# MoE normalisation moved to ScalarE, router and weight work shifted by one expert, first two gates spread by TensorE, tree tails placed behind the step's products

## The diff under test

- MoE stages: `xn` is made by ScalarE (`x * rstd + shift`) where VectorE made it (`(x - mean) * rstd`), except for the first two batches of the first stage; GpSimd makes the extra `shift`. In the first batch of the second MoE stage the router, statistics and normalisation steps stand one expert later. The high and low parts of the weights for later stages also move on by one slot.
- First batch: the rows of gates 1 and 2 no longer come back from DRAM. VectorE repeats each selected weight 128 times along a row (`repeats`), TensorE transposes that (`spread`), ScalarE copies the result to `avT` and `att`. The second piece of the `up` weights is split in two for VectorE's subtraction.
- TensorE's wait at the end of attention for the shared bank moves into the second MoE stage, ahead of its third expert.
- Tree stages: the outer products of a step (`tree_out`) are issued ahead of the transposes of that step. In the last tree the copy of `yT`, the additions and the last normalisation change places.

```diff
--- before.py
+++ after.py
@@ -164,6 +164,8 @@
         UP_A, UP_B = slice(0, 4 * P), slice(4 * P, NX * 2 * P)
+        UP_B1, UP_C = slice(4 * P, 8 * P), slice(8 * P, NX * 2 * P)
         ident = sb("ident_s", [P, P])
@@ -229,6 +231,9 @@
+        repeats = lgT, ck_x
+        first_gates = avT[:], att[:].rearrange("p t h e -> p (t h e)")
         tout_hi, tout_lo = (t[:, 0:4, :].rearrange("p a (c d) -> p (a c) d", c=4) for t in (QS, KS))
@@ -276,7 +281,7 @@
                 "moe": ("gate_ps", "up_ps", "silu", "sg", "h", "h_hi", "h_lo", "down", "lg_ps",
-                        "r_exp_in", "r_exp", "r_chain", "ghl", "ghl_ps", "gT"),
+                        "r_exp_in", "r_exp", "r_chain", "ghl", "ghl_ps", "gT", "repeated", "spread_ps", "spread"),
                 "attn": ("w_ps", "prep_ps", "q_hi", "q_lo", "k_hi", "k_lo", "rope_cos", "rope_sin", "rot", "rot_hi", "rot_lo",
@@ -327,7 +332,7 @@
-        SCALED = [7, 8, 9, *range(15, 24)]
+        SCALED = [*range(2, 24)]
@@ -381,6 +386,9 @@
                 for k in range(NE // 2):
+                    if m == b == k == 0:
+                        continue
                     if b:
@@ -389,7 +397,7 @@
             gates_out(0, 0)
-            sp.wait_ge(w_ready["up"], 2)
+            sp.wait_ge(w_ready["up"], 3)
             sp.dma_start(attw_raw, d["attw"]).then_inc(s_raw["attw"], 16)
@@ -494,12 +502,16 @@
                         for i in range(NX):
-                            if (b or p == A + 1) and i == (1 if last else 2):
+                            late = int(first and p == A + 1)
+                            if (b or late) and i == (1 if last else 2 + late):
                                 rstd_of(n0 + b - 2)
+                                shift_of(n0 + b - 2)
                             if last and i == 8:
                                 rstd_of(n0 + b - 1)
-                            if first and p == 0 and i == 1:
+                                shift_of(n0 + b - 1)
+                            if first and p == 0 and i == 5:
                                 rstd_of(2)
+                                shift_of(2)
                             if p == 0:
@@ -507,8 +519,8 @@
                                 weights_low("tin", i // 2 - 2)
-                            elif b < 3 and i in (1, 4, 7) and 3 * b + i // 3 < 7:
-                                k = 3 * b + i // 3
+                            elif b < 3 and i in (1, 4, 7) and 0 < 3 * b + i // 3 < 8:
+                                k = 3 * b + i // 3 - 1
                                 weights_low(*(("tout", k) if k < 4 else ("mixw", k - 4)))
@@ -573,7 +585,7 @@
                                         mixture_rstd(NB - 1)
-                                elif t == (1 if final else 4) and (not final or b == 1):
+                                elif t == (2 if final else 4) and (not final or b == 1):
                                     n = n0 - 1 if final else n0 + b - 1
@@ -689,7 +701,8 @@
                         first = b == 0
-                        r0 = 3 if first and p == 0 else 0
+                        late = int(first and p == A + 1)
+                        r0 = 3 if first and p == 0 else late
                         for i in range(NX):
@@ -701,12 +714,22 @@
                                 tail_copy(p, b)
-                            if first and i == 0 and p == 0:
-                                weights_high("down", 0)
-                                weights_T(s, 0)
-                            if first and p == 0 and i in (2, 5):
-                                x_high(1 + i // 5, 1 + i // 5)
-                            if (b or p == A + 1) and i == (5 if last else 6):
+                            if first and p == 0:
+                                if i == 0:
+                                    weights_high("down", 0)
+                                    weights_T(s, 0)
+                                if i < 2:
+                                    act.wait_ge(s["spread_ps"], i + 1)
+                                    copy(first_gates[i], bank[:, (psT, psO)[i], :]).then_inc(s["spread"], 1)
+                                if i == 2:
+                                    x_high(1, 1)
+                                if i == 6:
+                                    normalised(2, 2)
+                                if i == 8:
+                                    x_high(2, 2)
+                            if (b or late) and i == (2 if last else 3 + late):
+                                normalised(n0 + b - 2, before_of(b - 1))
+                            if (b or late) and i == (5 if last else 6 + late):
                                 x_high(n0 + b - 2, before_of(b - 1), psR if last and ahead else psT)
@@ -724,8 +747,8 @@
                                 weights_high("tin", i // 2 - 1)
-                            if p > 0 and b < 3 and i in (0, 3, 6) and 3 * b + i // 3 < 7:
-                                k = 3 * b + i // 3
+                            if p > 0 and b < 3 and i in (0, 3, 6) and 0 < 3 * b + i // 3 < 8:
+                                k = 3 * b + i // 3 - 1
                                 weights_high(*(("tout", k) if k < 4 else ("mixw", k - 4)))
@@ -734,6 +757,7 @@
                     hidden_high(NB - 1, NX - 1)
+                    normalised(n0 + NB - 2, NB - 2)
                     x_high(n0 + NB - 2, NB - 2, psR if ahead else psT)
@@ -829,7 +853,7 @@
                             nb, nt = (b, t + 1) if t < TREES - 1 else (b + 1, 0)
-                            if not first and t == (3 if final and b == 1 else 2):
+                            if not first and t == 2:
                                 tail_copy(p, b)
@@ -842,9 +866,9 @@
                                 mixture_scaled(NB - 1)
-                            if final and b == 1 and t == 2:
+                            if final and b == 1 and t == 3:
                                 normalised(n0 - 1, NB - 1)
-                            if final and b == 1 and t == 4:
+                            if final and b == 1 and t == 5:
                                 x_high(n0 - 1, NB - 1)
@@ -1058,46 +1082,45 @@
                         chain = n0 + b - 2
+                        late = int(first and p == A + 1)
                         for i in range(NX):
...
                                 if i == 1:
-                                    dve.wait_ge(s_x[2], 16)
                                     normalised(1, 1)
-                                    normalise(2, 2)
+                                if i == 2:
+                                    up_low(1, UP_C)
+                                if i == 3:
+                                    x_low(1, 1)
                                     dve.wait_ge(w_hi["down"], 1)
...
                                     V.tensor_tensor(lo, src, hi.bitcast(F32), ALU.subtract).then_inc(w_ready["down"], 1)
-                                if i == 2:
-                                    x_low(1, 1)
-                                if i == 3:
-                                    normalised(2, 2)
                                 if i == 4:
                                     router_1(s, 1, psR)
+                                    dve.wait_ge(s_x[2], 16)
+                                    normalise(2, 2)
                                 if i == 5:
...
                                     router_2(s, 1, 3)
-                                if i == 7:
+                                if i == 8:
                                     x_low(2, 2)
                             elif not last:
-                                if i == 0:
+                                if i == late:
                                     router_1(s, b + 1, psR)
-                                if 2 <= i <= 5:
-                                    router_2(s, b + 1, i - 2)
-                            if b or p == A + 1:
-                                if i == 0:
+                                if 2 <= i - late <= 5:
+                                    router_2(s, b + 1, i - late - 2)
+                            if b or late:
+                                if i == late:
                                     if chain < NB:
...
                                     statistics(chain, before_of(b - 1))
-                                if i == 1:
+                                if i == 1 + late:
                                     aggregate(chain)
-                                if i == (3 if last else 4):
-                                    normalised(chain, before_of(b - 1))
-                                if i == (5 if last else 7):
+                                if i == (5 if last else 7 + late):
                                     x_low(chain, before_of(b - 1), psR if last and ahead else psT)
@@ -1123,8 +1146,12 @@
-                                dve.wait_ge(s_G[(i - 1) // 2], 16 * (NB * (p // 2) + b + 1))
```

(60 more changed lines are left out.)

## The program it belongs to

```python
x = x + 0.5 * moe(_layernorm(x))          # L0_ffn
x = x + attn(_layernorm(x))               # L0_attn
x = x + 0.5 * moe(_layernorm(x))
x = x + 0.5 * tree(x)                     # L1_ffn, no norm
x = x + mixture(x)                        # L1_attn
x = x + 0.5 * tree(x)

def moe(x):                               # 8 experts, top 2, one shared
    scores = softmax(x @ router_w)
    sel = top_k(scores + expert_bias, 2)
    ...
    for e in range(8):
        y_e = silu(x @ w1[e]) * (x @ w3[e]) @ w2[e]
    return shared_out + sum of the selected y_e, weighted by scores

def tree(x):                              # 8 trees, 255 nodes each
    logits = x @ W_in.T + b_in
    ...                                   # path by the signs of the logits
    return (silu(logits) * on_path) @ W_out.T
```

## The kernel as it stood

| | |
|---|---|
| median of three runs | 653.43 us (653.19 to 653.55) |
| profiled execution, own time | 654.81 us |
| its span in the profile | 653.0 us |
| PE (TensorE matmul) busy | 584.8 us, 90% |
| DVE (VectorE) busy | 477.7 us, 73% |
| ACT (ScalarE) busy | 431.8 us, 66% |
| POOL (GpSimd) busy | 337.1 us, 52% |
| granted TensorE clock, mean | 0.939 |

### Its profile

How to read it: one execution, slowest core, us unless ns; L and a number is a source line. 1 busy time by engine, 2 the same in 40 slices (tenths; PEclk the granted TensorE clock), 3 DMA queues, 4 the chain that set the end, 5 groups by cost and what they waited for, 6 DMA issues and landing times.

```text
span 653.0 us, 9774 instructions
## 1 busy us (share of the span) xinstructions
PE 584.8 (90%) x3062; PEld 423.1 (65%) x3062; DVE 477.7 (73%) x1023; ACT 431.8 (66%) x707; POOL 337.1 (52%) x288
## 2 busy tenths in 40 slices
PE   4799999699997899879889799999999889879996
PEld 3587777454554455557768576777688776657774
DVE  5789887678886858398798786686746768847763
ACT  3466645467874857367466488878876659867774
POOL 2345556410001000067556778878864446958876
PEclk9799999658997969899899799999999999989999
DMA  8421331665463700603234000000000000000000
GB/s 254 169 66 65 130 118 45 184 158 102 131 121 97 139 8 3 234 0 130 71 125 129 2 0 2 2 1 1 1 2 1 0 2 2 1 0 18 17 16 18
DMA packets 21588, 41.83 MB, mean 64 GB/s; under 512 B 2897, under 2 KB 7633, under 8 KB 20273
## 3 DMA queue, kind: packets, MB, share of 16 engines
q1 hardware_dynamic: 21536, 41.21, 22.2%
HBM read 33.73 MB, written 7.47 MB: 63 GB/s over the span
## 4 chain that ended last, share of the span: by engine, by line
PE 52%; issue 20%; POOL 10%; ACT 8%; DVE 8%; DMA 1%; POOLq 0%; ACTq 0%; DVEq 0%
PE bank L1346 8%; PE bank L1348 7%; PE bank L1347 7%; POOL QS L492 5%; PE bank L1341 4%; PE bank L1456 4%; PE bank L1453 4%; PE bank L1454 4%; PE bank L1574 3%; PE bank L1594 3%; ACT xn L600 2%; PE bank L1723 2%; DVE xn L924 2%; PE bank L1438 1%; ACT KS L593 1%
## 5 line engine op out<-in xcount | busy, mean ns | idle before, releaser
L492 POOL TENSOR_TENSOR QS<-work,KS 128x512 fp32r<-128x512 f32 x72 | 94.5, 1313 | 127.0 <-ACT KS L593 127.0
L593 ACT ACTIVATE KS<-work 128x512 fp32r<-128x512 f32 x160 | 96.3, 629 | 48.4 <-DVE work L1131 47.5
L583 POOL TENSOR_TENSOR QS<-work,KS 128x512 fp32r<-128x512 f32 x88 | 111.9, 1297 | 29.6 <-ACT KS L593 29.2
L812 ACT ACTIVATE work<-bank,tb_s 128x512 f32<-128x512 f32 x128 | 81.5, 686 | 41.5 <-PE bank L1348 39.2
L1273 DVE SCALAR_TENSOR_TENSOR work<-bank,limit_s,work 128x512 f32<-128x512 f32 x128 | 89.7, 742 | 3.2 <-PE bank L1723 1.9
L756 ACT ACTIVATE work<-bank 128x1024 f32<-128x1024 f32 x64 | 77.8, 1247 | 19.6 <-PE bank L1594 12.9
L1226 DVE TENSOR_SCALAR dec<-bank,tb_s 128x512 bf16<-128x512 f32 x64 | 48.0, 749 | 51.5 <-PE bank L1348 51.2
L1346 PE MATMUL bank<-xhi,up_hi 128*128 128x512 f32 x144 | 63.0, 438 | 5.5 <-DVE work L1127 3.5
L1161 DVE SCALAR_TENSOR_TENSOR work<-work,caps_s 128x256 f32<-128x256 f32 x64 | 45.2, 707 | 26.3 <-ACT work L756 25.9
L1346 PE MATMUL bank<-xhi,tin_s 128*128 128x512 f32 x128 | 62.9, 491 | 0.0
L452 POOL TENSOR_TENSOR rstd<-veps,mhalf 128x4 f32<-128x4 f32 x24 | 27.6, 1152 | 64.2 <-DVE veps L918 64.2
(11 more groups left out here) (155 smaller groups left out, 1346.0 us busy)
## 6 DMA issues: line engine op xcount, KB each, us to landing
tin_s<-g_rows SPq DMA_DIRECT2D x32, 512.0 KB, 5.6
QS<-q_rows SPq DMA_DIRECT2D x14, 192.0 KB
KS<-k_rows SPq DMA_DIRECT2D x14, 192.0 KB
q_rows<-mix_w SPq DMA_DIRECT2D x8, 256.0 KB, 2.9
k_rows<-mix_w SPq DMA_DIRECT2D x8, 256.0 KB, 2.3
QS<-q_rows SPq DMA_DIRECT2D x18, 96.0 KB
KS<-k_rows SPq DMA_DIRECT2D x18, 96.0 KB
X<-in_x SPq DMA_DIRECT2D x4, 256.0 KB, 6.1
```

The source lines that it names most:

```text
L492: nc.gpsimd.tensor_tensor(node_lo[j % LAG], h_s[:, j % 4, :], node_hi[j % LAG].bitcast(F32), ALU.subtract).then_inc(s["h_lo"], 1)
L583: nc.gpsimd.tensor_tensor(node_lo[j % NODES], h_s[:, j % 4, :], node_hi[j % NODES].bitcast(F32), ALU.subtract).then_inc(s["h_lo"], 1)
L593: return nc.scalar.activation(dst, src, ACT.Copy, **kw)
L812: nc.scalar.activation(act_s[:, j % 4, :], bank[:, j % 4, :], ACT.Silu, bias=tb[:, i:i + 1]).then_inc(s["silu"], 1)
```

## Timing with the edit

Run time went down by 3.4%.

The changed kernel takes 631.25 us (629.68 to 633.03, four runs) against 653.49 us in the same comparison: a ratio of 0.966, 95% interval 0.963 to 0.969.

A forecast was written before the change was run, and what follows sets the result against it. TensorE, busy nine tenths of the span, was taken as the bound. Terms 2.5 + 1.5 + 2.4 + 0.6 + 1.5 + 4 = 12.5 us off 653.4, less 1.5 us of costs, gave 642.4 us, between 637.5 and 649.

The forecast's parts named there:

- The bound and the direction: Whole kernel: TensorE bounds it, busy nine tenths of the span; removing its stops makes it faster, chance 0.88.
- the clock: Granted clock falls to 1.2 GHz after TensorE's stops; returns booked: 1.5 us first gates, 0.6 stage ends, 0.5 last tree.
- Normalisation on ScalarE: MoE stages: ScalarE makes xn; 2.4 us at both ends, 0.6 us of clock, about 1.5 us from waits inside.
- stage ends: Ends of both MoE stages: four pieces take 1.64 us on ScalarE, not 3.0 on VectorE; 1.2 us each, 2.4 us.
- the term for the waits inside the stages: Inside the MoE stages: other waits for VectorE's tokens, some 3 us of the 17.6, shrink by about 1.5 us.
- First gates: First MoE stage's start: transposes replace the DRAM round trip; 2.5 us of the stop and 1.5 us of clock gained.
- the stop of 3.2 us goes: First gates: two products of transposes replace the DRAM round trip, ending TensorE's 3.2 us stop; 2.5 us kept.
- The last tree: yT's copy no longer queues behind the 1.64 us normalisation: 3.5 of the 4.5 us stop go, plus 0.5 of clock.
- The entry of the second MoE stage: Second MoE stage's start: a cost, 1.5 us deducted for later router work and more ScalarE queueing.
- The rival: ScalarE delays silu and high parts 1.6 us in each of ten batches, TensorE's clock drops; 658 us; slower 0.07.

## Review

### Why the prediction was right in direction and wrong in size

The kernel went from 653.5 to 631.3 us, and the main cause is that TensorE no longer waits for normalised tokens (xn) inside the MoE stages, since ScalarE makes them: with xn made by VectorE again, at its old slots, and nothing else put back, the kernel took 642.1 us. TensorE's waits for the tokens of the MoE stages, the very first normalisation apart, went from 13.8 to 5.6 us. The rest came from three other places where TensorE stood on another engine's queue: the token transposes of the first tree (3.7 us of waits before, none after), the last tree (4.5 us on the copy of yT and 1.9 on dec, the tree's path decisions from VectorE, before; 0.5 and 0.4 after) and the entry of the second MoE stage (0.8 and 1.1 us, gone). In all, TensorE's idle time fell by 15.8 us and its busy time, by a better clock, by 6.9 us. The forecast was 642.4 us, half of the gain. The bound and the direction were right; the sum had the waits inside the MoE stages too small, left the first tree out, and took the second MoE stage's entry for a cost and the first gates for a gain. Point by point:

- **The bound and the direction** were right: TensorE's stops set the time, and the granted clock (0.51 in the seven microseconds behind the stop at the second MoE stage's entry, 1.00 there once the stop is gone) makes them dearer than they look. The forecast took 2.6 us for the clock in all; TensorE's busy time fell by 6.9 us.
- **Normalisation on ScalarE** was sized at 4.5 us: 1.2 us for each of two stage ends, 0.6 us of clock, and 1.5 us as half of "some 3 us" of waits inside the stages. It was the largest part, 10.8 us between medians and 8.1 between spans with that part alone put back. At the stage ends the step was right, 3.0 us on VectorE against 1.66 us on ScalarE, and the stops fell from 3.58 and 3.51 to 2.49 and 2.44 us. What failed is the term for the waits inside the stages, twice. It was misread: from the 17.6 us on VectorE's xn both stage ends were taken off, but the end of the first stage stands in another line, of 3.6 us, so the waits inside came to 6.7 us (3.1, 1.9, 0.9 and 0.9) and not 3. And halving it had no reason: all four are gone, and one new wait of 0.7 us on ScalarE's xn has come in the first batch. With VectorE making xn again, the three inner waits of the second MoE stage were back with 6.2 us, and the stage became 6.2 us longer. Most of it is VectorE's slow pieces beside GpSimd, which the forecast took into account at the stage ends alone: four take 1.9 to 3.0 us there and 1.1 us with GpSimd quiet, and in the stage's second and third batch that excess (1.8 and 1.3 us) is as long as the wait (1.84 and 1.31). The rest of the 3.1 us in the first batch is that VectorE came to them late; whether by its queue or by the slot, one expert later than ScalarE's, is open. The Trainium skill, "SBUF — State Buffer", section "Who interferes with whom", says that VectorE and GpSimd contend for one shared pair of ports as an exclusive lock, while ScalarE has its own; the trace agrees, as one 128x128 piece took 0.34 us alone and up to 1.31 us beside GpSimd, about as long as one GpSimd operation (1.26 us), and ScalarE's four took 1.66 us beside GpSimd as without.
- **First gates** were sized as a gain of 4.0 us and were a loss of some 2 us in the first batch. With the old first batch put back alone, the kernel took 626.5 us instead of 631.3. The failed step is "the stop of 3.2 us goes": the DMA was only the last 0.72 us of that wait, and VectorE was busy until then with normalising, statistics and the down weights' low part. Reordering them brought the gate product forward by 4.3 us and put a stop of 4.0 us on the down weights' low part in its place, with seven microseconds at half clock behind it. With only the spreading kept and VectorE's old order, the first batch was over (the next batch's first hidden product) at 47.7 us of the span, against 46.6 with the round trip through DRAM: VectorE's two copies put 0.8 us ahead of everything, as much as the 0.7 to 0.9 us of DMA wait that the spreading removes, and the four normalising pieces there took 2.2 us instead of 1.1.
- **The last tree** was sized at 4.0 us, 3.5 of the stop on yT and 0.5 of clock, and gave 7.2 (8.6 between the traces when its slots alone were put back, 3.9 between the medians). The mechanism was right: the yT copy queued behind a normalisation, and 4.0 us of that stop went. Left out was the stop of 1.93 us on dec that ends the batch before it, of which 1.5 us went; too small was the clock, with 3.4 us at half clock behind the stop on yT (an estimate from these: at most 1.7 us).
- **The first tree** was not in the sum at all and gave 4.4 us. The diff moves a step's products ahead of the transposes in all tree stages, and the table of waits before had the line for it, 3.7 us in four waits on ScalarE's xn of 0.9 us each. With the products put behind again, the wait was back at 0.92 us and the first tree at 98.8 us, from 94.3.
- **The entry of the second MoE stage** was booked as a cost, 1.5 us for later router work and more ScalarE queueing, and its stretches gave 6.1 us. With it alone put back, the kernel took 636.3 us, and 4.1 us of the 6.1 were lost again. The failed step took work one expert later for pure delay, where it takes router and statistics out of VectorE's queue just when TensorE needs VectorE's hidden product to go on: VectorE started that product 0.2 us behind its last addition of the attention stage, and 2.7 us behind it with the old entry. TensorE's moved wait for the shared bank was put back together with it, so its share is open.
- **The rival** (ScalarE delays silu and the high parts by 1.6 us in each of ten batches) did not come about: ScalarE went from 66% to 71% busy, and the second MoE stage behind its first batch became 4.6 us shorter.

Put back one at a time, the order of products and transposes, the last tree's slots, the first batch, the normalisation and the entry add to 17 us between medians (2.1 + 3.9 - 4.8 + 10.8 + 5.1), not 22. Each of these differences is uncertain by some 3 to 4 us, so the missing 5 us say nothing. Each read in its own stretch, where the traces agree better, they are 4.4, 8.6, -1.9, 6.2 and 4.1 us, together 21.4.

### What to carry to other kernels

Read a wait's releaser and then what that engine did before it: if it was busy with its own queue until just before, a faster transfer gains nothing, and reordering only chooses who waits next. Put work that is ready ahead of work that may have to wait on an engine that executes in order; in the first tree it took away four waits of 0.9 us. Price an operation moved to another engine by every wait that it ends, not by one of them, and small repeated waits by their number: 0.9 us four times was larger than the forecast for a whole stage end. Before taking a known stop off a line of the wait table, see that it is counted in that line, and give a reason for every term that is halved: here 6.7 us of waits were read as 3, booked as 1.5, and all of them went.

### What the runs showed of the hardware

- VectorE's fp32 normalising piece of 128x128 took 0.33 to 0.35 us in all 27 pieces of the kernel before that no GpSimd operation overlapped, and up to 1.31 us beside GpSimd's 1.26 us operations; ScalarE's took 0.48 to 0.53 us each, overlapping, and 1.64 to 1.67 us for four, whether GpSimd was busy or not, in the kernels before and after.
- The clock's half stretches lay at different places in kernels with alike code, and moved unchanged attention between 128.4 and 131.6 us. The Trainium skill, "TensorE: Matmul & The Clock Gate", section "What's actually happening", says that the gate looks at activity in a rhythm that runs free of the kernel's start, so that the point where the clock changes varies from run to run; the spread here fits that, but no run here shows that it is the cause. A part must be judged in its own stretch of the trace.
